# A wait ahead of GpSimd's result scatters in the first mixture of experts

**Profiler page.** How to read it: one execution, slowest core, us unless ns; L and a number is a source line. 1 busy time by engine, 2 the same in 40 slices (tenths; PEclk the granted TensorE clock), 3 DMA queues, 4 the chain that set the end, 5 groups by cost and what they waited for, 6 DMA issues and landing times.

```text
span 2254.6 us, 35192 instructions
## 1 busy us (share of the span) xinstructions
PE 1651.8 (73%) x9963; PEld 1389.5 (62%) x9963; DVE 1114.7 (49%) x4216; ACT 696.7 (31%) x1433; POOL 993.9 (44%) x1025
## 2 busy tenths in 40 slices
PE   4899996999569999999999928860000029999954
PEld 4677775777459999899988828850000016666632
DVE  4465557655564454677677855684000002222248
ACT  0323332232134444456555520020000014444422
POOL 2000004453557777767544410027777745554520
PEclk9999998999879999999999969985555569999965
DMA  3164555743368875999789546501110012232258
GB/s 115 39 122 70 100 88 110 140 85 86 76 154 202 210 201 166 226 238 239 200 212 226 170 108 135 115 15 51 54 50 24 3 25 79 80 89 76 81 181 284
DMA packets 325470, 277.63 MB, mean 123 GB/s; under 512 B 72641, under 2 KB 301782, under 8 KB 325178
## 3 DMA queue, kind: packets, MB, share of 16 engines
q1 hardware_dynamic: 260026, 207.65, 39.3%
q0 software_dynamic: 31488, 55.94, 7.7%
q10 hardware_dynamic: 33792, 12.06, 2.0%
HBM read 167.37 MB, written 109.43 MB: 123 GB/s over the span
## 4 chain that ended last, share of the span: by engine, by line
PE 51%; issue 15%; DMA 13%; DVE 10%; POOL 6%; ACT 3%; SPq 1%; DVEq 1%; POOLq 0%; ACTq 0%
PE zp L703 9%; DMA slots_cap<-arena 7%; PE zp L979 6%; PE tp L860 6%; POOL slots_cap L604 5%; PE tp L870 4%; PE tp L992 3%; PE zp L882 3%; PE gp L882 3%; PE gp L800 2%; PE tp L785 2%; PE zp L870 2%; DMA arena<-slots 2%; DMA out<-arena 2%; DVE arena L1673 2%
## 5 line engine op out<-in xcount | busy, mean ns | idle before, releaser
L604 POOL DMA_INDIRECT slots<-arena x256 | 255.7, 999 | 529.5 <-DVE arena L1454 375.2
L644 POOL DMA_INDIRECT results<-arena x304 | 304.1, 1000 | 198.4 <-DVE arena L1514 107.4
L604 POOL DMA_INDIRECT slots_cap<-arena x256 | 253.9, 992 | 269.6 <-issue 226.3
L703 PE MATMUL zp<-arena 128*128 128x256 f32 x1024 | 243.4, 392 | 45.9 <-ACT arena L1033 45.6
L972 PE MATMUL gp<-arena 128*128 128x128 f32 x160 | 26.6, 288 | 309.7 <-DVE arena L1673 309.7
L703 PEld LDWEIGHTS zp<-arena 128*128 128x128 f32 x1024 | 197.9, 197 | 76.5 <-ACT arena L1033 47.9
L666 POOL DMA_INDIRECT results<-arena x160 | 160.6, 1004 | 169.6 <-DVE arena L1688 130.9
L972 PEld LDWEIGHTS gp<-arena 128*128 128x128 f32 x160 | 17.3, 142 | 343.5 <-issue 305.7
L860 PE MATMUL tp<-arena 128*128 128x256 f32 x912 | 223.6, 381 | 0.5 <-issue 0.5
L1529 DVE SCALAR_TENSOR_TENSOR arena<-tp,arena 128x256 f32<-128x256 f32 x304 | 134.9, 482 | 128.4 <-PE tp L870 105.1
L860 PEld LDWEIGHTS tp<-arena 128*128 128x128 f32 x912 | 162.8, 192 | 16.9 <-issue 0.9
(11 more groups left out here) (256 smaller groups left out, 3258.9 us busy)
## 6 DMA issues: line engine op xcount, KB each, us to landing
arena<-in_L_ffn_W SPq DMA_DIRECT2D x304, 192.0 KB
arena<-results SPq DMA_DIRECT2D x56, 512.0 KB, 5.3
arena<-slots SPq DMA_DIRECT2D x152, 134.0 KB
arena<-taps SPq DMA_DIRECT2D x64, 224.0 KB, 4.5
slots_cap<-arena SPq DMA_DIRECT2D x20, 536.0 KB
arena<-slots_cap SPq DMA_DIRECT2D x40, 268.0 KB, 2.9
arena<-in_x SPq DMA_DIRECT2D x8, 1024.0 KB, 10.0
arena<-arena SPq DMA_DIRECT2D x128, 64.0 KB
```

The costliest lines, as they stand in the source:

```text
L604: g.indirect_dma_start(slots[m], bass.IndirectOffsetOnAxis(ap=slot[:, k, blk:blk + 1].bitcast(U32), axis=0), rows[:, blk, :], None, bounds ...
L644: g.indirect_dma_start(results, bass.IndirectOffsetOnAxis(ap=row_at[:, q:q + 1].bitcast(U32), axis=0), y_tiles[:, q, :], None, bounds_chec ...
L703: t.matmul(dst, wg[:, j, k, :], xs[c][:, :, k, 0:P], start=(k == 0), stop=False)
```

**Old kernel.**

| | before |
|---|---|
| median of 3 runs | 2257.38 us (2242.71 to 2260.65) |
| the profiled execution | 2256.38 us |
| its span | 2254.6 us |
| PE busy | 1651.8 us (73%) |
| DVE busy | 1114.7 us (49%) |
| POOL busy | 993.9 us (44%) |
| ACT busy | 696.7 us (31%) |
| results scatters of the first MoE (L644), POOL | 304.1 us in 304, idle before them 198.4 us |
| sends (L604) to slots, POOL | 255.7 us in 256 |
| ACT waiting for tiles (L1138) from DMA | 50.0 us |
| PE busy from 950 to 1100 us | 150.00 us |

**Task.**

```python
logits = jnp.einsum('bsd,de->bse', x, Wg)
top_logits, top_idx = jax.lax.top_k(logits, TOP_K)
top_w = jax.nn.softmax(top_logits, axis=-1)
onehot = jax.nn.one_hot(top_idx, NUM_EXPERTS, dtype=x.dtype)
C = jnp.sum(onehot * top_w[..., None], axis=-2)
h = jnp.einsum('bsd,edf->bsef', x, W1)
g = jnp.einsum('bsd,edf->bsef', x, W3) + b3
act = jax.nn.silu(h) * g
out = jnp.einsum('bse,bsef,efd->bsd', C, act, W2)
```

**Modification.** Ahead of a pair's two result scatters GpSimd waits for one semaphore more: the first of the three gate products of the pair two further on. The last two pairs have no such wait.

```diff
                     done += beside[T]
                 pool.wait_ge(sem("y_ready"), T + 1)
+                if T < NP - 2:
+                    pool.wait_ge(sem("act_ready"), FC0 * (T + 2) + 1)
                 for q in (2 * (T % PT), 2 * (T % PT) + 1):
                     g.indirect_dma_start(results, bass.IndirectOffsetOnAxis(ap=row_at[:, q:q + 1].bitcast(U32), axis=0),
                                          y_tiles[:, q, :], None, bounds_check=2 * TOKENS - 1, oob_is_err=False
```

**Outcome.** About level: a run takes 0.36% more time than it did.

The changed kernel takes 2265.10 us in the median (2257.17 to 2270.49) and the kernel before 2257.38 us (2242.71 to 2261.34) over 29 runs of each. The ratio is 1.0036, with a 95% interval of 1.0029 to 1.0044: slower by 8.1 us (1.0036 - 1 times 2257.4), at least 6.5 and at most 9.9.

A forecast was written before the change was run, and what follows sets the result against it. The prediction took TensorE to bound the first mixture of experts, with slack on GpSimd. Two stalls growing by 2.1 us gave 2257.4 + 2 x 2.1 = 2261.6 us; with uncertain traffic it predicted 2260 us, between 2247 and 2270 us.

The forecast's parts named there:

- Direction and mechanism: First mixture of experts: result scatters start 2.1 us later, delaying the path only where SyncE waits for a group's last scatter.
- both places: Where SyncE's results load, ahead of further tiles, waits for a group's last scatter: loads at 901.24 and 1131.23 us.
- The second stall: ScalarE's wait for tiles after the results load at 1131.23 us, 5.76 us before, should grow by 2.1 us.
- That GpSimd carries the delay through the double sends: First place: GpSimd runs without a pause since the double sends, so it carries the 2.1 us from their start.
- The first stall: ScalarE's wait for tiles after the results load at 901.24 us, 5.56 us before, should grow by 2.1 us.
- That nobody waits elsewhere: VectorE takes the result buffers up again only three pairs later, so mostly nobody waits for the delay outside two places.
- The sum: Both stalls grow by 2.1 us: 2257.4 + 2 x 2.1 = 2261.6 us.
- traffic that might give something back: Results traffic moves against the weight loads, which may give back or take a microsecond or two.
- The other side: Later scatters let tile loads pass ahead; the stage loses most of its 22 us of stalls, giving about 2240 us.

**Why the prediction was right, and where its sum was too small.**

**Direction and mechanism: right.** It said that GpSimd's scatters would start 2.1 us later, that in most pairs nobody would wait for them, and that the delay would reach the end where SyncE waits for the last scatters of a group ahead of the next tiles. The scatters start 2.1 to 2.2 us later at both places; from pair 2 to pair 61 the pace of the pairs did not change (within 0.02 us), and between the two places it did not either (217.34 us before, 217.19 us now); and the main cause of the measured 8.1 us is these two places, with 4.4 of the 6.5 us that the traces can place (2.2 us each). With the wait for the 28 pairs ahead of them alone, the kernel took 5.4 us more (2.7 to 7.9), and with it for the other 122 pairs 2.3 us more (-0.5 to 5.0). With the two first loads of results freed of their wait for the scatters, the traces with and without the added wait differed by 0.5 us at the first place and by nothing at the second. SyncE issues a group's first load of results, a fill and then the tiles, in that order. It waits for the scatters first, so it is the order of its own program that puts a delayed write of old results ahead of new tiles that don't need it.

**The second stall: right in size.** Forecast 2.1 us, measured 2.0 us in the changed kernel (7.78 against 5.76 us), and 2.3 us with the wait for pair 111, the group's last, alone. Put off by one pair period (4.15 us) more, that one wait made it 11.51 us.

**That GpSimd carries the delay through the double sends: right.** With the wait only for pairs 44 to 48, the last scatter of pair 55 stood as late as with all waits (2.70 and 2.68 us behind SyncE's last load, against 0.58 us before).

**The first stall: right in the middle, wide in single executions.** Forecast 2.1 us, measured 3.45 us in the changed kernel (9.01 against 5.56 us), 1.52 us with the wait for pairs 44 to 48 alone and 0.95 us with it for the 28 pairs ahead of the two places. The start of the last scatter moved by 2.1 us in all three. What varied is how soon SyncE went on behind it (3.60, 2.65 and 2.19 us after its start, and 3.04 us before) and how long the tiles were under way (10.2, 9.2 and 9.1 us, and 8.7 us before). Four executions without a wait there stood 5.56 to 5.96 us.

**That nobody waits elsewhere: the step that failed.** The prediction counted two places and put the rest at nothing. One more is the end of the stage, the row of the last six scatters, 1.29 us each, that starts with pair 149's; held to the last pair's gate products it starts and ends 0.95 us later. The forecast hadn't followed the last pair that has the wait. The other is the third group, the last 40 pairs: from pair 117 to pair 149 the changed kernel took 140.36 us and the one before 139.12 us, and five executions without the wait there took 138.3 to 139.1 us, two with it 140.2 and 140.4 us. In the changed kernel TensorE waited 0.7 us for gate products of VectorE and before it did not; why the rest of the third group is longer is open.

**The sum: half of what was measured.** 2 x 2.1 = 4.2 us were forecast by it, and the predicted time took back 1.6 us more for traffic that might give something back; it gave nothing back that a run shows. Against the kernel before, the traces with the wait show 2.2 us at the first place (from 0.9 to 4.3 in three), 2.2 us at the second, 0.9 us at the end and 1.2 us in the third group, 6.5 us of the 8.1. That the predicted 2260 us lies near the measured time owes something to how small all of this is beside 2257 us.

**What stays open.** Three changed kernels took longer than their traces place at the waits. With the wait for pair 111 alone it was 7.0 us (4.3 to 9.7) for a stall that grew by 2.3 us, and with that for pairs 44 to 48 alone 4.7 us (2.0 to 7.4) for 1.5 us. With the two first loads freed, the kernel with and the kernel without the wait differed by 6.0 us in the medians (2251.71 and 2245.74 us), of which 3.3 us can be put down to the wait in their traces. Single executions differ by up to 5.5 us already before the first pair, where all these programs are the same (the first silu began between 647.0 and 652.5 us), so one trace of each can't find the missing 3 to 5 us.

**The other side** (tile loads pass ahead, 2240 us) did not come: ScalarE's waits for tiles went from 50.0 to 51.2 us, and the kernel became slower.

**What to carry to other kernels.**

An engine with slack can still be late at a seam. Ask of each delay which in-order issuer waits for its last item, and what else stands behind that wait in the issuer's program. If an engine runs without a pause up to the seam, any delay put in before arrives there whole. Then look at the last items of the stage, where work in a row on a slack engine becomes the end. And repeat the trace of a stall before its size is taken for the cost: here one delay of 2.1 us made it longer by 0.95, 1.52 and 3.45 us.

**What the runs showed of the hardware that was not expected.**

The same tile load, behind the same results load and fill, took between 8.7 and 10.2 us from issue to use at the end of the first group. SyncE's next load came 3.0 to 3.6 us after the start of the group's last scatter in four kernels without the added wait there, and 2.2 to 3.6 us in three with it. The final sum, which waits for its stores to DRAM, took 82.2 us before (2172.4 to 2254.6) and 84.7 us after (2180.6 to 2265.3). It took 85.6 us with the wait for pair 111 alone, and 81.9 us with those for pairs 44 to 48, though none of these kernels differs there. So a difference of 3 us between two single executions is nothing there. With the wait for all but the two places the second stall was 3.82 us, shorter than the 5.76 us before: the tiles took 7.0 us from issue to use there, and 10.3 us before; no run explains it.
